# An edge goes through both sorts of a graph kernel in four 16-bit numbers instead of five

## The chip, the cores and the metric

The kernel runs on one core of a Trainium2 chip. The metric is the device time of one execution in microseconds (us). The core has five engines that run side by side and meet through semaphores: TensorE (PE, with its weight loads, PEld), VectorE (DVE), ScalarE (ACT), GpSimd (POOL) and SyncE (SP), and 16 DMA engines behind them.

## The reference

A graph with 3125 nodes of 256 features and 53125 weighted edges goes through two layers:

```python
# layer 0, on x after layer norm and relu; its result is added to x
# (layer 1 likewise on the new x)
msg_fwd = w * x[col, :c_half]
x_fwd = segment_sum(msg_fwd, row, num_segments=n) / clip(deg_row, 1.0)
msg_bwd = w * x[row, c_half:]
x_bwd = segment_sum(msg_bwd, col, num_segments=n) / clip(deg_col, 1.0)
out = concatenate([x_fwd, x_bwd], axis=-1)
...
# layer 1: graph attention, eight heads and one output layer
h = x @ W.T + b
e = exp(-leaky_relu((h @ a[:d])[src] + (h @ a[d:])[dst]))
h_prime = segment_sum(e[:, None] * h[dst], src, num_segments=N)
```

Layer 0 needs the edges ordered by source (S) and ordered by destination (D); layer 1 uses the order by source again. The kernel makes both orders itself.

## The kernel before, in words

Nodes lie in 25 tiles of 128 rows. The edges lie on 128 partitions in 420 columns. In sorted order they stand in 464 chunks of 128 edges (232 groups of 256), and each group belongs to one node tile.

**The sort.** A counting sort gives every edge a position, that is a chunk and a lane (a partition) in it. Then the numbers of each edge are carried there by TensorE: for a column of 128 edges a one-hot matrix by lane, multiplied by a number of the edge, is the stationary side; a one-hot matrix by chunk is the moving side; the product is added up in PSUM, where after all 420 columns each place [lane, chunk] holds the number of the one edge that went there. Before, an edge has five such numbers: the float32 weight split into three bf16 parts (`w_part`, summed in `bank[0]`), half the other node's index (`half_index`, in `bank[1]`), and the index's odd bit with the row in the tile (`odd_and_lo`, in `bank[2]`).

The columns go in batches of ten, 42 batches to a sort part, and there are four parts: each order is cut into a first half of 224 chunks and a second one of 240. For each batch

- DVE (`place_batch`) compares lanes (L1070), compares chunks (L1071, as wide as the part), multiplies the lane one-hot by the three weight parts (L1075, three operations) and by the half index for six of the ten columns (L1077);
- ACT (`place_fields`) multiplies the lane one-hot by `odd_and_lo` for ten columns (L510) and by the half index for the other four (L513, `ACT_COLS`);
- PE (`place`) does five matmuls per column: L756 three times, L757 and L758, 50 in all.

The one-hots of a batch lie in one of two ring slots (`RING`; the profile shows the tiles as scratch, and as sort_ring with the end of rows_near). DVE may write a slot when PE has finished with it (`col_free`), ACT starts on `lane_ready`, PE on `col_ready` and `fields_ready`.

After a part, `merge` (L1085 to L1089) turns the sums in PSUM into `s_idx` (the row to gather), `s_w` (its weight) and `s_lo` (its row in the tile), and signals `edges_sorted`, for which POOL waits.

**The gather loops.** Layer 0 has two phases, by source and by destination, each with 116 steps of four chunks. Per step POOL sends four indirect DMAs (L404) that fetch 128 rows each into one of 16 slots; ACT scales the rows by the weights (`scale_rows`, L522); DVE makes the one-hots of the next step (`one_hots`, L1095) and adds the sums of an earlier one into the tile (`add_sums`, L1103, twice); PE sums the rows (`sum_rows`, L770, eight passes a step).

**Where the parts lie.** Part 0 (S, 224 chunks) runs alone before the first gather, with the normalisation of x and the positions of the order D between its batches. Part 1 (S, 240) is woven into steps 0 to 51 of the first phase, part 2 (D, 224) into steps 56 to 107 of it, and part 3 (D, 240) into steps 0 to 51 of the second phase. 42 batches are spread over 52 steps (`SPREAD`), so ten steps have none. From step 52 of the second phase no sort runs; the dense work of layer 1 starts towards its end.

The order on each engine is written out by hand in program order; there is no planner. In the prologue DVE splits the keys and finds the positions (`first_positions`, `set_positions`, L1036), POOL makes the fields of the edges (`weight_parts`, `index_fields`, L449 to L452).

## Time and profile before

| what | us |
|---|---|
| median of 3 runs | 3403.02 (3402.63 to 3412.17) |
| profiled execution, own time | 3402.89 |
| its span in the profile | 3401.0 |
| PE busy | 2456.3 (72%) |
| DVE busy | 2032.7 (60%) |
| POOL busy | 1933.9 (57%) |
| ACT busy | 1755.9 (52%) |
| mean granted TensorE clock | 0.816 of full speed |

The stages of the span: prologue to 61.6 us, sort part 0 to 313.3, the first phase of gathers to 1024.6 with parts 1 and 2 in it, the second phase to about 1738 with part 3 in its first half; then layer 1. Busy shares are means over all of these. A figure like [4.99 <-remote] in a row of the timeline is the engine's idle time before the instruction and what the profile holds to have ended it; "remote" is something that it could not name. An "x3" says that a row joins three equal instructions one behind the other. Matmuls overlap: the distance from one to the next is their cost, not their length.

### The profile page before, as it was taken

To read this page: it belongs to the slowest core of one execution; us is meant where nothing else is said; L and a number is where in the kernel's file an instruction comes from. 1 tells how busy PE (TensorE), PEld (TensorE's weight loads), DVE (VectorE), ACT (ScalarE), POOL (GpSimd) and SP (SyncE) were. 2 spreads that over 40 slices of the span, in tenths; PEclk is the share of its full clock that TensorE was granted. 3 is DMA by queue.
4 is the path that set the end of the run, shared out by engine and by line. 5 is a ranking of instruction groups with operands and counts; after the bars stand their busy time and mean duration, and the time that the engine had idled before them with its cause. 6 is when DMAs were issued, how large, how long until landed. Compare 5 with 4: busy or idle time off the path is not lost. (4 is left out here: it accounts for less than half of the span.)

```text
span 3401.0 us, 49916 instructions
## 1 busy us (share of the span) xinstructions
PE 2456.3 (72%) x16596; PEld 1847.8 (54%) x16596; DVE 2032.7 (60%) x4366; ACT 1755.9 (52%) x5175; POOL 1933.9 (57%) x2009
## 2 busy tenths in 40 slices
PE   7898889788886998544476777777775666656563
PEld 3787788678875887433343333333334444444442
DVE  7997778678766787321355666566667233323336
ACT  2786677667765777322233434344438344444444
POOL 1002666666666666666635566556547466666664
PEclk7998899889887999655588888888887777777776
DMA  1010111111132111211355565555550233333335
GB/s 58 1 40 15 42 44 44 44 44 44 44 42 45 44 44 44 54 46 47 47 115 165 159 172 162 157 164 162 165 127 19 81 89 88 90 91 88 89 91 77
DMA packets 114897, 270.70 MB, mean 80 GB/s; under 512 B 34543, under 2 KB 51670, under 8 KB 114646
## 3 DMA queue, kind: packets, MB, share of 16 engines
q0 software_dynamic: 89088, 245.53, 29.9%
q1 hardware_dynamic: 25558, 21.98, 2.0%
q8 instruction: 139, 2.28, 0.3%
q14 instruction: 112, 0.92, 0.1%
HBM read 250.96 MB, written 16.42 MB: 79 GB/s over the span
## 5 line engine op out<-in xcount | busy, mean ns | idle before, releaser
L404 POOL DMA_INDIRECT rows_near<-table_a,s_idx_S x464 | 470.7, 1015 | 301.5 <-issue 112.8
L404 POOL DMA_INDIRECT given<-table,s_idx_S x464 | 446.0, 961 | 308.2 <-DVE scratch L1294 129.6
L404 POOL DMA_INDIRECT rows_near<-table,s_idx_S x464 | 446.9, 963 | 276.2 <-issue 124.4
L1103 DVE TENSOR_TENSOR work<-work,bank 128x129 f32 (+2 forms) x928 | 390.7, 421 | 336.7 <-remote 152.2
L404 POOL DMA_INDIRECT rows_near<-table_b,s_idx_D x464 | 453.9, 978 | 238.8 <-issue 106.8
L770 PE MATMUL bank<-rows_near,oh 128*128 128x129 f32 x1856 | 343.8, 330 | 230.2 <-issue 118.4
L895 PE MATMUL bank<-scratch,oh 128*128 128x512 f32 x928 | 491.8, 679 | 4.8 <-issue 3.0
L756 PE MATMUL bank<-scratch 128*128 128x224 bf16 (+1 forms) x2520 | 421.6, 276 | 58.9 <-issue 32.3
L770 PEld LDWEIGHTS bank<-rows_near,oh 128*128 128x128 f32 x1856 | 288.4, 231 | 269.5 <-issue 221.6
L605 ACT ACTIVATE e_att<-lrelu 128x32 f32<-128x32 f32 (+1 forms) x232 | 50.0, 215 | 742.9 <-DVE lrelu L1283 482.4
L756 PE MATMUL bank<-rows_near,sort_ring 128*128 128x224 bf16 (+1 forms) x2520 | 405.6, 270 | 30.8 <-issue 22.4
L880 PE MATMUL bank<-sort_ring,scratch 128*128 x2784 | 160.9, 170 | 339.4 <-ACT scratch L601 307.1
L880 PEld LDWEIGHTS bank<-sort_ring,scratch 128*128 128x128 bf16 x2784 | 140.1, 100 | 472.0 <-issue 453.5
L510 ACT ACTIVATE scratch<-scratch,given 128x128 bf16<-128x128 bf16 x840 | 286.1, 388 | 187.9 <-DVE scratch L1070 182.9
L510 ACT ACTIVATE sort_ring<-sort_ring,given 128x128 bf16<-128x128 bf16 x840 | 286.5, 388 | 158.9 <-DVE sort_ring L1070 150.4
L895 PEld LDWEIGHTS bank<-scratch,oh 128*128 128x128 f32 x928 | 194.3, 221 | 215.0 <-issue 184.1
L756 PEld LDWEIGHTS bank<-scratch 128*128 128x128 bf16 x2520 | 254.3, 103 | 100.7 <-issue 69.0
L592 ACT ACTIVATE scratch<-iota_f,s_lo_S 128x128 f32<-128x128 f32 x928 | 293.5, 389 | 20.0 <-PE bank L851 15.4
L756 PEld LDWEIGHTS bank<-rows_near,sort_ring 128*128 128x128 bf16 x2520 | 249.2, 100 | 60.9 <-issue 36.6
L522 ACT ACTIVATE rows_near<-rows_near,s_w_D 128x128 f32<-128x128 f32 x464 | 163.3, 394 | 221.1 <-DMA rows_near<-table_b,s_idx_D 198.4
L758 PE MATMUL bank<-scratch 128*128 128x224 bf16 (+1 forms) x840 | 232.1, 276 | 13.5 <-issue 13.4
L757 PE MATMUL bank<-scratch 128*128 128x224 bf16 (+1 forms) x840 | 231.9, 276 | 13.5 <-issue 13.4
(217 smaller groups left out, 4611.8 us busy)
## 6 DMA issues: line engine op xcount, KB each, us to landing
rows_near<-table_a,s_idx_S POOLq DMA_INDIRECT x464
rows_near<-table_b,s_idx_D POOLq DMA_INDIRECT x464
rows_near<-table,s_idx_S POOLq DMA_INDIRECT x464
given<-table,s_idx_S POOLq DMA_INDIRECT x464
table<-scratch SPq DMA_DIRECT2D x25, 260.0 KB, 2.0
table<-scratch SPq DMA_DIRECT2D x25, 128.5 KB, 2.9
xs<-in_x SPq DMA_DIRECT2D x1, 3072.0 KB
out_x<-scratch SPq DMA_DIRECT2D x24, 128.0 KB, 1.7
```

What stands on the lines that cost most here:

```text
L404: nc.gpsimd.indirect_dma_start(out=to, out_offset=None, in_=table[:, :], in_offset=bass.IndirectOffsetOnAxis(ap=s_idx[order][:, c:c + 1], ...
L510: last = nc.scalar.activation(oh_i2[n % RING][:, j, :], oh_lane[n % RING][:, j, :], ACT.Copy, scale=odd_and_lo[o][:, c:c + 1])
L522: nc.scalar.activation(rows0[:, slot, 0:HALF], rows0[:, slot, 0:HALF], ACT.Copy, scale=s_w[o][:, c:c + 1]).then_inc(rows_scaled, 1)
L592: last = nc.scalar.activation(off_by[:, side + k, :], iota_f[:, 0:P], ACT.Abs, scale=-1.0, bias=s_lo["S"][:, bass.ds(q * QUAD + k, 1)])
L605: nc.scalar.activation(e_att[:, u % 2, 0:QUAD * heads], lrelu[:, u % 2, 0:QUAD * heads], ACT.Exp, scale=-1.0).then_inc(e_ready[o], 1)
L756: nc.tensor.matmul(bank[0][:, at:to], oh_w[n % RING][f][:, j, :], chunks, start=start and f == 0, stop=stop and f == 2)
L757: nc.tensor.matmul(bank[1][:, at:to], oh_i1[n % RING][:, j, :], chunks, start=start, stop=stop)
L758: last = nc.tensor.matmul(bank[2][:, at:to], oh_i2[n % RING][:, j, :], chunks, start=start, stop=stop)
L770: nc.tensor.matmul(sum0(g), oh[:, slot, :], rows0[:, slot, :], start=(k % GP == 0), stop=(k % GP == GP - 1)).then_inc(chunks_summed, 1)
L880: last = nc.tensor.matmul(bank[2 + u % 2][:, k * heads:(k + 1) * heads], ohT[:, u % 2, k * P:(k + 1) * P], s_parts[:, f, bass.ds(tiles[k / ...
L895: mm = nc.tensor.matmul(bank[4 + u % 2 * 2 + k // GP][:, 0:width], lanes, rows, start=(k % GP == 0), stop=(k % GP == GP - 1))
L1103: v.tensor_add(a, a, psum).then_inc(sum_free[o], 1)
```

## The change

An edge's numbers become four: the upper 16 bits of the weight as a bf16 as they are (`w_coded[0]`), and three fp16 numbers with 12 bits each: the lower 12 bits of the weight (`w_coded[1]`), the other node's index (`node_coded`), and the row in the tile with the four weight bits left over (`row_mid_f`). A 12-bit number is coded by adding 2^13 (`CODE`) to it and reading the 16 bits as an fp16; after the sums, `merge` takes the bits out of the float32 in PSUM with shifts and masks. So a batch has two weight products instead of three on DVE and four matmuls per column instead of five on PE; the low code is summed in `bank[7]`, and the users of that bank during the sort of the positions move to `bank[5]` and `bank[6]`. `merge` has seven operations instead of five. In part 0 ACT does the node product for three columns instead of four and DVE for seven instead of six. `weight_parts` (seven linked operations on POOL) becomes `weight_codes` (three), `index_fields` goes from four to five, and DVE's bit operations from three for each order to three ahead of the first (two of them for the weight) and one ahead of the second.

```diff
...
 BATCHES = COLS // BATCH
-ACT_COLS = 4
+CODE = 1 << 13
+ACT_COLS = (3, 4, 4, 4)
...
 RING = 2
-FIELDS = 6 * P
+FIELDS = 5 * P
...
         nat_w = given[:, 2, :]
-        half_f = {"S": given[:, 2, :], "D": given[:, 1, :]}
+        node_f = {"S": given[:, 2, :], "D": given[:, 1, :]}
         def pairs(row, dt):
             return given[:, row, :].bitcast(dt).rearrange("p (c two) -> p c two", two=2)
-        bits = [prep[:, 0:COLS], prep[:, COLS:2 * COLS], given[:, 14, :].bitcast(I32)]
-        w_part = [pairs(3 + f, BF16) for f in range(3)]
+        row_bits, w_low, w_mid = prep[:, 0:COLS], prep[:, COLS:2 * COLS], given[:, 14, :].bitcast(I32)
+        w_coded = [pairs(3, BF16), pairs(4, FP16)]
+        row_coded = given[:, 5, :].bitcast(U16)[:, 0:COLS]
...
         chunk = {"S": pairs(7, FP16), "D": pairs(11, FP16)}
-        half_index = {"S": pairs(8, FP16), "D": pairs(12, FP16)}
-        odd_and_lo = {"S": given[:, 9, :], "D": given[:, 13, :]}
+        node_coded = {"S": pairs(8, FP16), "D": pairs(12, FP16)}
+        row_mid_f = {"S": given[:, 9, :], "D": given[:, 13, :]}
...
         oh_lane = [ring_field(r, 0) for r in range(RING)]
-        oh_w = [[ring_field(r, 1 + f) for f in range(3)] for r in range(RING)]
-        oh_i2 = [ring_field(r, 4) for r in range(RING)]
-        oh_i1 = [ring_field(r, 5, FP16) for r in range(RING)]
+        oh_w = [[ring_field(r, 1), ring_field(r, 2, FP16)] for r in range(RING)]
+        oh_row = [ring_field(r, 3, FP16) for r in range(RING)]
+        oh_node = [ring_field(r, 4, FP16) for r in range(RING)]
...
         q_out = [sem(f"q_out{i}") for i in range(4)]
-        rank_banks = (bank[6:8], bank[4:8])
+        rank_banks = (bank[6:8], bank[4:7])
         def batch_after(step):
...
             def both(a):
                 return a.unsqueeze(2).to_broadcast([P, COLS, 2])
-            def weight_parts():
-                a, b = given[:, 10, :], given[:, 11, :]
-                link(g.tensor_copy(w_part[0], both(nat_w[:, :])))
-                link(g.tensor_copy(a, w_part[0][:, :, 0]))
-                link(g.tensor_tensor(a, nat_w[:, :], a, ALU.subtract))
-                link(g.tensor_copy(w_part[1], both(a)))
-                link(g.tensor_copy(b, w_part[1][:, :, 0]))
-                link(g.tensor_tensor(b, a, b, ALU.subtract))
-                link(g.tensor_copy(w_part[2], both(b)))
-
-            def index_fields(o, n):
+            def weight_codes():
+                g.tensor_copy(pairs(3, U16), nat_w.bitcast(U16).rearrange("p (c two) -> p c two", two=2)[:, :, 1:2].to_broadcast([P, COLS, 2]))
+                pool.wait_ge(bits_made, 1)
+                g.tensor_scalar(pairs(4, U16), both(w_low), float(CODE), None, ALU.add)
+                link(g.tensor_scalar(w_mid, w_mid, float(CODE + 16), None, ALU.add))
+
+            def index_fields(o, n, other):
                 pool.wait_ge(bits_made, n)
-                g.tensor_copy(half_index[o], both(bits[0]))
-                g.tensor_copy(half_f[o], bits[0])
-                link(g.tensor_tensor(bits[1], bits[1], bits[2], ALU.add))
-                g.tensor_scalar(odd_and_lo[o], bits[1], 1.0, None, ALU.add).then_inc(fields_made, 1)
+                link(g.tensor_scalar(node_coded[o].bitcast(U16), both(other), float(CODE), None, ALU.add))
+                g.tensor_copy(node_f[o], node_coded[o][:, :, 0])
+                link(g.tensor_tensor(row_bits, row_bits, w_mid, ALU.add))
+                link(g.tensor_copy(row_coded, row_bits))
+                g.tensor_copy(row_mid_f[o], row_coded.bitcast(FP16)).then_inc(fields_made, 1)
             pool.wait_ge(q_edges["w"], 32)
-            weight_parts()
-            index_fields("S", 1)
+            weight_codes()
+            index_fields("S", 1, nat["dst"])
...
                 nc.gpsimd.memset(work[:, t:t + BLOCK, C:HD], 0.0).then_inc(acc_zeroed, 1)
-            index_fields("D", 2)
+            index_fields("D", 2, nat["src"])
...
                     c = b * BATCH + j
-                    last = nc.scalar.activation(oh_i2[n % RING][:, j, :], oh_lane[n % RING][:, j, :], ACT.Copy,
-                                                scale=odd_and_lo[o][:, c:c + 1])
-                    if j < ACT_COLS:
-                        last = nc.scalar.activation(oh_i1[n % RING][:, j, :], oh_lane[n % RING][:, j, :], ACT.Copy,
-                                                    scale=half_f[o][:, c:c + 1])
+                    last = nc.scalar.activation(oh_row[n % RING][:, j, :], oh_lane[n % RING][:, j, :], ACT.Copy,
+                                                scale=row_mid_f[o][:, c:c + 1])
+                    if j < ACT_COLS[part]:
+                        last = nc.scalar.activation(oh_node[n % RING][:, j, :], oh_lane[n % RING][:, j, :], ACT.Copy,
+                                                    scale=node_f[o][:, c:c + 1])
...
             def scale_rows(o, phase, q):
...
             def tile_totals(n):
                 pe.wait_ge(columns_added, n + 1)
-                nc.tensor.matmul(bank[7][:, 0:T], summed[:, COLS - 1:COLS].to_broadcast([T, P]), ident[0:T, 0:T],
+                nc.tensor.matmul(bank[6][:, COLS:COLS + T], summed[:, COLS - 1:COLS].to_broadcast([T, P]), ident[0:T, 0:T],
...
             def rank_tile(n, t, mask):
...
                 for j in range(2):
-                    last = nc.tensor.matmul(bank[7][0:1, (2 + j) * P:(3 + j) * P], tile_of[:, j:j + 1], ident[:, :],
+                    last = nc.tensor.matmul(bank[5][0:1, j * P:(j + 1) * P], tile_of[:, j:j + 1], ident[:, :],
...
                     chunks = oh_chunk[n % RING][:, j, 0:to - at]
-                    for f in range(3):
-                        nc.tensor.matmul(bank[0][:, at:to], oh_w[n % RING][f][:, j, :], chunks, start=start and f == 0, stop=stop and f == 2)
-                    nc.tensor.matmul(bank[1][:, at:to], oh_i1[n % RING][:, j, :], chunks, start=start, stop=stop)
-                    last = nc.tensor.matmul(bank[2][:, at:to], oh_i2[n % RING][:, j, :], chunks, start=start, stop=stop)
+                    for f, w_bank in enumerate((bank[0], bank[7])):
+                        nc.tensor.matmul(w_bank[:, at:to], oh_w[n % RING][f][:, j, :], chunks, start=start, stop=stop)
+                    nc.tensor.matmul(bank[1][:, at:to], oh_node[n % RING][:, j, :], chunks, start=start, stop=stop)
+                    last = nc.tensor.matmul(bank[2][:, at:to], oh_row[n % RING][:, j, :], chunks, start=start, stop=stop)
...
             def sum_rows(o, phase, q):
...
                 rank_tile(0, t, in_tile[:, t, :])
+            pe.wait_ge(w_evac, 1)
             tile_row(0)
-            pe.wait_ge(w_evac, 1)
...
                 link(v.tensor_copy(tile_no, lo_i[:, :]))
-            def index_bits(key, other):
-
-                v.tensor_scalar(bits[0], other, 1, None, ALU.logical_shift_right)
-                v.tensor_scalar(bits[1], other, 1, 7, ALU.bitwise_and, ALU.logical_shift_left)
-                v.tensor_scalar(bits[2], key, P - 1, None, ALU.bitwise_and).then_inc(bits_made, 1)
+            def weight_bits():
+
+                w = nat_w.bitcast(I32)
+                v.tensor_scalar(w_low, w, (1 << 12) - 1, None, ALU.bitwise_and)
+                v.tensor_scalar(w_mid, w, 12, 15, ALU.logical_shift_right, ALU.bitwise_and)
+
+            def index_bits(key):
+
+                v.tensor_scalar(row_bits, key, P - 1, 4, ALU.bitwise_and, ALU.logical_shift_left).then_inc(bits_made, 1)
             def mask_tile(t, mask):
...
             def first_positions(n):
                 dve.wait_ge(offsets, n + 1)
-                link(v.tensor_scalar(cap[:, :], bank[7][:, 0:T], float(GP * P - 1), None, ALU.add))
+                link(v.tensor_scalar(cap[:, :], bank[6][:, COLS:COLS + T], float(GP * P - 1), None, ALU.add))
...
                 dve.wait_ge(tiles_in_row, n + 1)
-                v.tensor_copy(group_tile[o][0:1, TILE_AT:], bank[7][0:1, 2 * P:2 * P + GROUPS])
+                v.tensor_copy(group_tile[o][0:1, TILE_AT:], bank[5][0:1, 0:GROUPS])
             def place_batch(part, o, h, b):
...
                 dve.wait_ge(lane_ready, n + 1)
-                for f in range(3):
-                    v.tensor_tensor(two(oh_w[slot][f]), two(oh_lane[slot]), along(w_part[f], P), ALU.mult)
-                skip = ACT_COLS
-                v.tensor_tensor(two(oh_i1[slot][:, skip:, :]), two(oh_lane[slot][:, skip:, :]), along(half_index[o], P, skip),
+                for f in range(2):
+                    v.tensor_tensor(two(oh_w[slot][f]), two(oh_lane[slot]), along(w_coded[f], P), ALU.mult)
+                skip = ACT_COLS[part]
+                v.tensor_tensor(two(oh_node[slot][:, skip:, :]), two(oh_lane[slot][:, skip:, :]), along(node_coded[o], P, skip),
...
             def merge(part, o, h):
                 at, to = CUT[h], CUT[h + 1]
-                odd, node = s_odd[:, 0:to - at], s_node[:, 0:to - at]
+                high, low, node, row = [a[:, at:to].bitcast(I32) for a in (bank[0], bank[7], bank[1], bank[2])]
+                s_bits, s_mid = s_odd[:, 0:to - at].bitcast(I32), s_node[:, 0:to - at].bitcast(I32)
                 dve.wait_ge(col_free, RING + (part + 1) * BATCHES)
-                link(v.tensor_scalar(node, bank[2][:, at:to], -1.0, None, ALU.add))
-                link(v.tensor_scalar(odd, node, float(P), None, ALU.is_ge))
-                v.scalar_tensor_tensor(out=s_idx[o][:, at:to], in0=bank[1][:, at:to], scalar=2.0, in1=odd, op0=ALU.mult, op1=ALU.add)
-                v.tensor_copy(s_w[o][:, at:to], bank[0][:, at:to])
-                link(v.scalar_tensor_tensor(out=s_lo[o][:, at:to], in0=odd, scalar=-float(P), in1=node, op0=ALU.mult, op1=ALU.add))
+                v.tensor_scalar(s_idx[o][:, at:to], node, 13, (1 << 12) - 1, ALU.logical_shift_right, ALU.bitwise_and)
+                link(v.tensor_scalar(s_mid, row, 17, 255, ALU.logical_shift_right, ALU.bitwise_and))
+                v.tensor_scalar(s_bits, row, 1, 15 << 12, ALU.logical_shift_right, ALU.bitwise_and)
+                link(v.tensor_scalar(s_lo[o][:, at:to], s_mid, -1.0, None, ALU.add))
+                link(v.tensor_scalar(s_mid, low, 13, (1 << 12) - 1, ALU.logical_shift_right, ALU.bitwise_and))
+                link(v.tensor_tensor(s_bits, s_bits, s_mid, ALU.bitwise_or))
+                link(v.tensor_tensor(s_w[o][:, at:to].bitcast(I32), s_bits, high, ALU.bitwise_or))
...
             def one_hots(o, phase, q):
...
             dve.wait_ge(q_edges["dst"], 32)
-            index_bits(nat["src"], nat["dst"])
+            dve.wait_ge(q_edges["w"], 32)
+            weight_bits()
+            index_bits(nat["src"])
...
                     add_columns(1)
-                    index_bits(nat["dst"], nat["src"])
+                    index_bits(nat["dst"])
...
                 if b == 16:
```

## Rows read from the trace of the kernel before

**Rows 1.** Stretches: length, busy PE, PEld, DVE, ACT, POOL (instructions), clock, DMA share, GB/s.

```profile
61.60:160.00 98.40, 86.65 (x808) 77.30 (x808) 95.52 (x192) 69.75 (x228) 12.32 (x9) 0.94 0.01 1
160.00:245.00 85.00, 78.91 (x706) 67.32 (x704) 82.47 (x135) 68.31 (x214) 0.00 (x0) 0.98 0.10 28
245.00:313.40 68.40, 65.78 (x673) 63.19 (x670) 60.85 (x82) 52.16 (x175) 2.81 (x1) 1.00 0.06 16
313.40:660.00 346.60, 297.13 (x2524) 263.22 (x2524) 260.86 (x415) 243.07 (x812) 224.53 (x224) 0.91 0.18 44
683.00:1004.00 321.00, 280.91 (x2487) 258.59 (x2485) 248.22 (x398) 233.82 (x784) 214.69 (x208) 0.90 0.19 44
1034.00:1371.00 337.00, 296.12 (x2524) 263.57 (x2524) 258.70 (x407) 242.03 (x808) 220.05 (x219) 0.92 0.18 44
1371.00:1580.00 209.00, 94.42 (x306) 69.99 (x305) 55.66 (x132) 57.91 (x146) 138.95 (x146) 0.52 0.20 49
```

**Rows 2.** Timeline of POOL: first gathers after the merge of part 1.

```profile
660.71 0.94 POOL L404 DMA_INDIRECT rows_near<-table_a,s_idx_S  x1 [3.31 <-DVEq L1090]
661.96 0.94 POOL L404 DMA_INDIRECT rows_near<-table_a,s_idx_S  x1 [0.31 <-issue]
```

**Rows 3.** Timeline of DVE late in part 0: start us, length us, operation.

```profile
241.73 0.81 DVE L1070 TENSOR_TENSOR sort_ring<-bank,given 128x1280 bf16<-128x1280 bf16 x1
...
243.69 2.28 DVE L1075 TENSOR_TENSOR sort_ring<-sort_ring,given 128x1280 bf16<-128x1280 bf16 x3
245.89 0.55 DVE L1077 TENSOR_TENSOR sort_ring<-sort_ring,given 128x768 f16<-128x768 bf16 x1
246.77 0.82 DVE L1070 TENSOR_TENSOR scratch<-bank,given 128x1280 bf16<-128x1280 bf16 x1 [0.33 <-PE bank L758]
```

**Rows 4.** Timeline of ACT beside the gathers, part 1.

```profile
610.16 0.40 ACT L510 ACTIVATE scratch<-scratch,given 128x128 bf16<-128x128 bf16 x1 [0.84 <-DVE scratch L1070]
...
612.51 1.84 ACT L510 ACTIVATE scratch<-scratch,given 128x128 bf16<-128x128 bf16 x6
614.26 2.43 ACT L522 ACTIVATE rows_near<-rows_near,s_w_S 128x128 f32<-128x128 f32 x8
```

**Rows 5.** Timeline of PE, part 1: lower clock, then higher.

```profile
332.78 0.80 PE L756 MATMUL bank<-scratch 128*128 128x240 bf16 x3
333.38 0.40 PE L757 MATMUL bank<-scratch 128*128 128x240 bf16 x1
...
349.58 1.94 PE L770 MATMUL bank<-rows_near,oh 128*128 128x129 f32 x8
...
585.36 0.47 PE L756 MATMUL bank<-scratch 128*128 128x240 bf16 x3
585.67 0.27 PE L757 MATMUL bank<-scratch 128*128 128x240 bf16 x1
```

**Rows 6.** Timeline of DVE, part 1: one batch, then a stop.

```profile
592.06 0.82 DVE L1070 TENSOR_TENSOR scratch<-bank,given 128x1280 bf16<-128x1280 bf16 x1
...
597.81 0.29 DVE L1103 TENSOR_TENSOR work<-work,bank 128x129 f32 x1 [0.15 <-DVE work L1103]
603.10 0.82 DVE L1070 TENSOR_TENSOR sort_ring<-bank,given 128x1280 bf16<-128x1280 bf16 x1 [4.99 <-remote]
```

**Rows 7.** Line L1070 from 340 to 650: instructions, idle time before them.

```profile
L1070 DVE TENSOR_TENSOR sort_ring<-bank,given x20: 816/824/825, 357.7 to 646.3; 128x1280 bf16<-128x1280 bf16 x20
...
  remote: 44.1, 9
```

**Rows 8.** Timeline of DVE: the merge after part 1.

```profile
658.59 0.41 DVE L1085 TENSOR_SCALAR scratch<-bank 128x240 f32<-128x240 f32 x1 [7.49 <-PE bank L758]
659.03 0.28 DVE L1086 TENSOR_SCALAR scratch<-scratch 128x240 f32<-128x240 f32 x1
```

**Rows 9.** Timeline of the prologue: POOL, DVE.

```profile
23.59 1.28 POOL L452 TENSOR_SCALAR given<-scratch 128x420 f32<-128x420 int32 x1
...
33.41 0.63 DVE L1036 COPY_PREDICATED scratch<-scratch,bank 128x420 f32<-128x420 uint16 x1 [4.93 <-PE bank L706]
```

## The prediction

> **What bounds the kernel now.** I read the busy table by stretches first [rows 1]. Each row gives its stretch, its length, the busy time of PE, PEld, DVE, ACT and POOL with their instructions, the clock granted to TensorE, the share of the DMA engines and GB/s. The reader is to see three regimes. In the first three rows (sort part 0, alone, 61.6 to 313.4) nothing is gathered. DVE is busy 82.47 of 85.00 us, 97%, between 160 and 245, and falls to 60.85 of 68.40 behind that while the clock stands at 1.00. The next three rows are the coupled parts: sort part 1, 2 and 3 beside the gathers of layer 0. No engine is full: PE has 297 of 347, DVE 261, ACT 243, POOL 225 with 224 gathers. The last row is the same gather loop with no sort beside it.
>
> Then I read the rate of the gathers out of the same rows, as the length over POOL's instructions: 346.6/224 = 1.547 us, 321/208 = 1.543, 337/219 = 1.539 with a sort beside them, 209/146 = 1.43 without one. Two gathers that wait for nothing follow at 661.96 − 660.71 = 1.25 us [rows 2]. So POOL's own pace isn't what sets the coupled parts, and the sort costs them some 0.11 us per gather above the stage without it.
>
> Third, the order of the instructions inside a batch. Late in part 0 two lane comparisons start 5.04 us apart (241.73, 246.77), and the second waits 0.33 us for PE's last matmul of the batch two before it [rows 3]: the two ring slots, not DVE, set the pace there. ACT starts a batch 0.84 us after its slot's lane comparison and then issues an operation every 1.75/6 = 0.292 us (612.51 to 614.26) [rows 4]. PE sends matmuls 0.31/3 = 0.10 us apart at the higher clock and 0.60/3 = 0.20 at the lower one [rows 5]. So a slot is held 0.84 + 14 × 0.292 + 50 × 0.10 = 9.9 us, and two slots give one batch per 5.0 us, as seen.
>
> In the coupled parts a batch with its step's one-hots and sums occupies DVE from 592.06 to 598.10, 6.04 us without a gap; then, at a step that has no batch, DVE stands 4.99 us before its next lane comparison, until something that the profile calls remote [rows 6]. Part 1 has 9 such stops, 44.1 us together [rows 7]. 42 batches of 6.04, ten steps without one at some 1.2, and 44.1 make 310 us for 52 steps, 1.49 per gather; merge and start make up the rest to 1.55.
>
> **The change part by part.** *One of three weight products goes.* Three take 2.28 us, so one is 0.76 [rows 3]. *One of five matmuls per column goes:* ten per batch at 0.10, 1.0 us of PE. *ACT does three node products instead of four in part 0 alone,* so 0.29 us less per batch there, and DVE does one column more: six take 0.55 and ten 0.76, so a column is worth 0.05; bounds 0 and 0.55/6 = 0.09.
>
> Part 0: its last stretch, 68.4 us at 5.04, holds 13 batches bound by the ring; the other 29 are DVE's. DVE's lose 0.76 − 0.05 = 0.71 each, 20.6 us. The ring's lose (0.29 + 1.0)/2 = 0.65 each, 8.4 us. Together **−29 us**. Were all 42 of the one or of the other kind, it would be 27 or 30. The new batch of DVE, some 5.3 us, still lies above the ring's 4.3 to 4.4, so the first group can't be caught by the ring.
>
> Coupled parts: DVE's batch falls from 6.04 to 5.28. ACT keeps 14 × 0.292 = 4.1 and four row scalings of 2.43/8 = 0.30 [rows 4], 5.3 us; POOL needs 4 × 1.25 = 5.0; PE loses 1.0. So by the step sum the batch goes to 5.3, 42 × 0.76 = 32 us per part or 0.153 per gather, and the pace to 1.39. Against it stands the last of [rows 1]: with no sort at all the loop runs at 1.43, at a clock of 0.52, since the same remote stops and a slower PE hold it. The two neighbours of the new pace are 1.39 and 1.43. I take 1.42, nearer to the measured stage, as I see no reason why a stage with a sort should run much faster than one without; the sort keeps PE's clock up, so a little below it is possible. That is 0.127 × 224 + 0.123 × 208 + 0.119 × 219 = 28.4 + 25.6 + 26.1 = **−80 us**. At 1.39 it is −100; at 1.48, where half the step sum is lost to the stops, −41. The fourth part of the reckoning, the steps without a sort, isn't touched.
>
> Merge: five DVE operations become seven. Two linked ones start 659.03 − 658.59 = 0.44 us apart [rows 8], and POOL stands 3.31 us waiting for this chain [rows 2], so it lies on the path: 2 × 0.44 × 4 = **+3.5 us**; bounds 0 and twice that, as the new chain has more links.
>
> Prologue, all at nothing. POOL's field building after the bits is at most eight operations of 420 or 840 numbers; the costliest such row is 1.28 us [rows 9], so 10 us from about 21, done by 32, and the first reader is part 0's first batch at 61.6 [rows 1]. Without that cover it would cost the whole 10. DVE has the same number of bit operations before part 0; its positions wait 4.93 us for PE in any case until 33.41 [rows 9], which hides any slowing of the chain ahead of them up to that. The new wait for the weights on DVE stands where POOL's wait for the same load stood. The totals and the tile row move to other PSUM banks, and the low code accumulates in bank 7, with no wait that isn't already over; bound, 0 to 1 us.
>
> Sum against the profiled execution (3402.9 us; span 3401.0 and 1.9 around it; the median shown is 3403.0, so they are one): 3403 − 29 − 80 + 3.5 = **3297 us**.
>
> **The clock, a rule weighed.** Over 160 to 245 PE has 6 us idle in short pieces with the clock at 0.98, and without a sort it has half its time idle at 0.52 [rows 1]; the coupled parts stand at 0.90 to 0.92. The Trainium skill, "TensorE: Matmul & The Clock Gate", section "HAM oscillation — how this bites in real kernels", says that idle gaps of PE between bursts of matmuls send its clock back to half, and that the next burst starts cold. By that rule taking matmuls away from a loop can make those left slower, and this is the third rival below; the trace agrees as far as the stage without a sort goes.
>
> **Rivals.**
>
> *The stops vanish (chance 0.13).* They may be the late end of PE's queue; with 1.0 us per batch less PE may catch up and POOL's own 1.25 would rule: 0.297 × 224 + 0.293 × 208 + 0.289 × 219 = −191, so 3403 − 29 − 191 + 3.5 = 3187 us. For it: PE is the busiest engine there. Against it: the loop without a sort doesn't reach 1.25.
>
> *The coupled parts don't answer (0.25).* Part 2 is 224 wide, part 1 is 240: 42 × 50 matmuls of 16 columns fewer and a shorter chunk comparison, yet 1.543 against 1.547 [rows 1]. If the steps are paced by the gathers' round and the stops, the parts stay: 3403 − 29 + 3.5 = 3377 us. Against it: DVE's 6.04 without a gap, which the width hardly changes and this change does.
>
> *PE's clock falls in the coupled parts (0.06), the one on the other side.* With a fifth less work PE idles in them as in the stage without a sort. At the lower level a part takes 42 × 40 × 0.20 + 52 × 1.94 = 437 us of PE (1.94 for the eight passes of a step's sums [rows 5]) against a mean of 335 now: +102 × 3 − 25 = 3684 us if it stays there throughout. At full clock the work is half, 218; it decides against the rest of the gain once the mean clock is below 218/(335 + 8.5) = 0.64. Against it: 0.98 in 160 to 245 with short idles.
>
> **How the numbers follow.** The forecast has 0.56, its own range 3278 (pace 1.39) to 3336 (1.48). For 8 in 10 the range takes in the parts that don't answer (3377) and goes down half of the way from 1.39 toward 1.25, to 3220; out stay the third rival and most of the first, 0.17. This kernel's measurements can tell about 0.3%, 10 us, from nothing. Faster by more than that: the forecast, the first rival and nearly all of the second (26 us), 0.91. Within it, 0.03: the second with a mishap of 16 us or more, or the third near its turning point. Slower 0.06.
>
> **What the profile after would show.** Part 0 shorter by 27 to 30 us, with two weight products per batch and DVE still near 97% busy in its middle. Coupled parts: POOL's time per gather at 1.39 to 1.48, DVE's batch at 5.3, the clock above 0.8; stops of 5 us before the lane comparison still some nine per part. If they go and the pace is 1.25 to 1.30, the first rival holds; if they lengthen and the pace stays at 1.54, the second; if the granted clock is under 0.64 there, the third. The merge chain longer by about 0.9 us at POOL's wait. Wrong would make the forecast above all what those remote stops are: I know their place and size, not their cause.

## The result and the profile after

The changed kernel takes 3356.41 us (median of 10, 3352.06 to 3361.42) against 3402.83 for the kernel before (10 runs beside them): a ratio of 0.9865, interval 0.9849 to 0.9881, or 46 us less (41 to 51). The profiled execution takes 3356.84 us, its span 3355.0. The time lies inside the range that was given and on the side that was given; the gain is 46 of the 106 us that were forecast. Its places, from the start of the named operation in both traces:

| stretch | before | after | difference | forecast |
|---|---|---|---|---|
| start to first lane comparison | 61.6 | 65.0 | +3.4 | 0 |
| part 0, to its merge | 251.7 | 224.4 | −27.3 | −29 |
| part 1, merge to merge | 345.3 | 340.6 | −4.7 | −28 + 0.9 |
| part 2, merge to merge | 344.4 | 341.6 | −2.8 | −26 + 0.9 |
| part 3, merge to merge | 368.2 | 361.1 | −7.1 | −26 + 0.9 |
| all the rest, the last merge in it | 2031.7 | 2024.1 | −7.6 | +0.9 |

I take the first and the last row for chance: the first lane comparison came between 61.0 and 65.3 us in the 14 profiles of this study, at 65.0 in a kernel with the old prologue and at 61.0 in one with the new, and from the last sum of layer 0 to the end the same code took 1619 to 1661 us in them (1619 to 1625 on one chip, 1646 to 1661 on the others).

The rows of the parts must not be read as the gain of the phases. From its first sum to its last, the first phase took 711.2 us before and 712.7 after, the second 703.3 and 689.4: what parts 1 and 2 gained by an earlier merge, the first phase did not keep.

The stretches of the changed kernel, with the columns of [rows 1]:

```profile
160.00:225.00 65.00, 58.74 (x514) 48.80 (x513) 62.35 (x102) 55.16 (x171) 0.00 (x0) 0.99 0.03 10
225.00:289.40 64.40, 57.68 (x575) 53.74 (x572) 57.20 (x76) 52.81 (x176) 2.81 (x1) 1.00 0.16 44
289.40:630.00 340.60, 258.19 (x2104) 223.15 (x2104) 230.59 (x370) 242.64 (x811) 219.35 (x224) 0.90 0.18 44
630.00:971.60 341.60, 254.69 (x2128) 226.65 (x2128) 231.57 (x386) 242.55 (x811) 231.11 (x224) 0.88 0.19 44
992.00:1333.00 341.00, 259.85 (x2118) 225.13 (x2117) 230.67 (x372) 244.49 (x817) 218.60 (x225) 0.89 0.20 45
1336.00:1520.00 184.00, 84.38 (x280) 63.62 (x280) 50.30 (x118) 51.70 (x130) 124.89 (x132) 0.53 0.20 51
```

In the coupled parts PE and DVE lost about 40 and 30 us of work each, and the stretches hardly moved: 1.52 us per gather against 1.54 to 1.55. The clock stayed at 0.88 to 0.90.

DVE late in part 0, beside [rows 3]:

```profile
226.80 0.81 DVE L1073 TENSOR_TENSOR sort_ring<-bank,given 128x1280 bf16<-128x1280 bf16 x1
...
228.76 1.55 DVE L1078 TENSOR_TENSOR sort_ring<-sort_ring,given 128x1280 bf16<-128x1280 bf16 x2
230.23 0.62 DVE L1080 TENSOR_TENSOR sort_ring<-sort_ring,given 128x896 f16<-128x896 bf16 x1
231.21 0.82 DVE L1073 TENSOR_TENSOR scratch<-bank,given 128x1280 bf16<-128x1280 bf16 x1 [0.36 <-PE bank L757]
...
235.73 0.82 DVE L1073 TENSOR_TENSOR sort_ring<-bank,given 128x1280 bf16<-128x1280 bf16 x1 [0.47 <-PE bank L757]
```

Two products take 1.55 where three took 2.28, the node product of seven columns 0.62 where six took 0.55, and the ring gives a batch per 4.4 to 4.5 us where it gave 5.04.

DVE beside the gathers, beside [rows 6]: the lane comparisons into slots "scratch", "sort_ring" and again "scratch", and what is ahead of the third.

```profile
400.48 0.82 DVE L1073 TENSOR_TENSOR scratch<-bank,given 128x1280 bf16<-128x1280 bf16 x1
...
406.65 0.82 DVE L1073 TENSOR_TENSOR sort_ring<-bank,given 128x1280 bf16<-128x1280 bf16 x1
...
411.67 0.29 DVE L1109 TENSOR_TENSOR work<-work,bank 128x129 f32 x1 [0.15 <-DVE work L1109]
417.55 0.83 DVE L1073 TENSOR_TENSOR scratch<-bank,given 128x1280 bf16<-128x1280 bf16 x1 [5.58 <-remote]
```

The batch with its step is down to 5.3 us of DVE's time (406.65 to 411.96), as worked out, and DVE waits the rest away. Its waits of this kind (those put down to "remote") from 330 to 630, 300 us of part 1, beside the 310 us of [rows 7]; nine long ones have become 19:

```profile
L1073 DVE TENSOR_TENSOR sort_ring<-bank,given x20: 816/823/825, 332.7 to 617.8; 128x1280 bf16<-128x1280 bf16 x20
...
  remote: 57.9, 19
```

What the slot waits for, from PE's timeline of the same time:

```profile
409.66 0.27 PE L757 MATMUL bank<-scratch 128*128 128x240 bf16 x1
409.76 1.06 PE L769 MATMUL bank<-rows_near,oh 128*128 128x129 f32 x8
411.85 0.36 PE L755 MATMUL bank<-rows_near,sort_ring 128*128 128x240 bf16 x2 [1.02 <-ACT sort_ring L509]
...
413.96 0.26 PE L755 MATMUL bank<-rows_near,sort_ring 128*128 128x240 bf16 x1 [0.36 <-issue]
...
417.52 0.26 PE L755 MATMUL bank<-rows_near,sort_ring 128*128 128x240 bf16 x1 [0.94 <-issue]
```

The last matmul that reads slot "scratch" is recorded at 409.66 and DVE may write the slot at 417.55, 7.6 us later; from 413 on PE's records come in small groups with holes that nothing explains. These holes lie in the middle of a batch, where PE waits for no other engine. From 330 to 630 such holes of over 0.15 us between two matmuls of one batch come to 23 us; beside SyncE's copies, below, there are none from 300 to 532. The Trainium skill, "Perfetto Trace Analysis", section "Tensor Engine Instruction (MATMUL, LD_WEIGHTS)", says that the end which the profile gives a matmul is worked out from its size, while its semaphore goes up only when PSUM has acknowledged the write. The trace agrees in that the release comes behind the recorded end, here by 7.6 us; the record alone would have PE done. DVE itself isn't kept from starting by a gather: its lane comparison of 406.65 starts beside the gather of 405.99, which lasts to 406.93. And PE gets ScalarE's signal at 411.85, beside the gather of 411.37.

GpSimd at the same time, its gathers that waited (the ones between follow mostly at 1.25 us):

```profile
393.65 0.94 POOL L406 DMA_INDIRECT rows_near<-table_a,s_idx_S  x1 [1.41 <-remote]
...
399.81 0.94 POOL L406 DMA_INDIRECT rows_near<-table_a,s_idx_S  x1 [1.47 <-remote]
...
405.99 0.94 POOL L406 DMA_INDIRECT rows_near<-table_a,s_idx_S  x1 [1.10 <-PE bank L769]
...
417.82 0.94 POOL L406 DMA_INDIRECT rows_near<-table_a,s_idx_S  x1 [1.76 <-remote]
```

Four gathers, 5.0 us, and a pause: 6.16 us. Behind a step without a batch two steps' slots come free together, GpSimd sends eight in a row, and the round is 11.8. In both cases PE's results (DVE at 417.55, GpSimd at 417.82) come only once GpSimd has paused. That is a theory at this point; the experiments try it. The kernel before had the same rounds:

```profile
394.97 0.94 POOL L404 DMA_INDIRECT rows_near<-table_a,s_idx_S  x1 [1.29 <-PE bank L770]
...
401.20 0.94 POOL L404 DMA_INDIRECT rows_near<-table_a,s_idx_S  x1 [1.44 <-PE bank L770]
...
413.15 0.94 POOL L404 DMA_INDIRECT rows_near<-table_a,s_idx_S  x1 [1.69 <-remote]
```

They took 6.23 us with a batch and 11.95 with a step without one. The change took some 0.1 us from either.

The merge, beside [rows 8] and, for GpSimd, [rows 2]:

```profile
630.03 0.41 DVE L1089 TENSOR_SCALAR s_idx_S<-bank 128x240 int32<-128x240 int32 x1 [8.09 <-remote]
...
632.30 0.40 DVE L1095 TENSOR_TENSOR s_w_S<-scratch,bank 128x240 int32<-128x240 int32 x1
```

```profile
633.03 0.94 POOL L406 DMA_INDIRECT rows_near<-table_a,s_idx_S  x1 [4.11 <-DVEq L1096]
```

From the merge's first operation to the gather that waits for it: 3.00 us, against 2.12 before.

### The profile page after: what moved, and what is told of

It is laid out like the page before. It is cut to its first block and busy times, and to the rows that moved or that the text cites. A ratio compares the mean times of both kernels' runs of the same rounds, so it can differ in the third digit from the quotient of the medians.

```text
span 3355.0 us, 46351 instructions
## 1 busy us (share of the span) xinstructions
PE 2290.4 (68%) x14916; PEld 1683.4 (50%) x14916; DVE 1915.3 (57%) x4204; ACT 1744.4 (52%) x5133; POOL 1921.3 (57%) x2007
## 5 line engine op out<-in xcount | busy, mean ns | idle before, releaser
L406 POOL DMA_INDIRECT rows_near<-table_b,s_idx_D x464 | 447.0, 963 | 241.4 <-issue 100.8
L769 PE MATMUL bank<-rows_near,oh 128*128 128x129 f32 x1856 | 331.2, 329 | 236.2 <-issue 131.2
L755 PE MATMUL bank<-scratch 128*128 128x240 bf16 (+1 forms) x1680 | 330.8, 279 | 115.8 <-ACT scratch L509 59.4
L755 PE MATMUL bank<-rows_near,sort_ring 128*128 128x240 bf16 (+1 forms) x1680 | 321.8, 272 | 94.7 <-ACT sort_ring L509 51.2
L509 ACT ACTIVATE scratch<-scratch,given 128x128 f16<-128x128 bf16 x840 | 284.0, 387 | 180.9 <-DVE scratch L1073 169.1
L509 ACT ACTIVATE sort_ring<-sort_ring,given 128x128 f16<-128x128 bf16 x840 | 284.0, 388 | 141.2 <-DVE sort_ring L1073 140.3
L755 PEld LDWEIGHTS bank<-scratch 128*128 128x128 bf16 (+1 forms) x1680 | 166.8, 103 | 159.5 <-issue 130.2
L757 PE MATMUL bank<-scratch 128*128 128x224 bf16 (+1 forms) x840 | 234.8, 279 | 10.6 <-issue 10.5
L756 PE MATMUL bank<-scratch 128*128 128x224 bf16 (+1 forms) x840 | 234.9, 280 | 7.0 <-issue 7.0
L757 PE MATMUL bank<-rows_near,sort_ring 128*128 128x224 bf16 (+1 forms) x840 | 228.4, 272 | 4.5 <-issue 4.4
```

Of the source, the lines that this page charges most:

```text
L406: nc.gpsimd.indirect_dma_start(out=to, out_offset=None, in_=table[:, :], in_offset=bass.IndirectOffsetOnAxis(ap=s_idx[order][:, c:c + 1], ...
L509: last = nc.scalar.activation(oh_row[n % RING][:, j, :], oh_lane[n % RING][:, j, :], ACT.Copy, scale=row_mid_f[o][:, c:c + 1])
L755: nc.tensor.matmul(w_bank[:, at:to], oh_w[n % RING][f][:, j, :], chunks, start=start, stop=stop)
L756: nc.tensor.matmul(bank[1][:, at:to], oh_node[n % RING][:, j, :], chunks, start=start, stop=stop)
L757: last = nc.tensor.matmul(bank[2][:, at:to], oh_row[n % RING][:, j, :], chunks, start=start, stop=stop)
L769: nc.tensor.matmul(sum0(g), oh[:, slot, :], rows0[:, slot, :], start=(k % GP == 0), stop=(k % GP == GP - 1)).then_inc(chunks_summed, 1)
```

## The experiments

Theory G, formed from the rows above: while indirect gathers follow one another without a pause, PE's completions are held back, so a step beside the gathers lasts four gathers and a pause, whatever the sort costs. Theory R: the two ring slots work as one, since a slot is released only when PE begins the next batch. The third is the forecast's own, that the sort's work sets the step. All variants are of the changed kernel unless said otherwise. Chips differ (the kernel before took 3365 to 3419 us beside these runs), so times are compared as ratios to it, and lengths of parts directly (us, from merge to merge; part 0 from the first lane comparison). A variant without a ratio has one execution, and stands here for its trace:

| variant | part 0 | part 1 | part 2 | part 3 | ratio to before |
|---|---|---|---|---|---|
| before | 251.7 | 345.3 | 344.4 | 368.2 | 1 |
| changed | 224.4 | 340.6 | 341.6 | 361.1 | 0.9865 (0.9849 to 0.9881) |
| no gathers | 224.6 | 252.0 | 247.0 | 253.8 | |
| SyncE's copies, first phase | 225.6 | 244.5 | 247.1 | 344.7 | |
| the same, kernel before | 253.7 | 275.9 | 275.1 | 357.3 | |
| GpSimd's copies, first phase | 224.6 | 246.8 | 247.9 | 350.5 | |
| GpSimd's copies in two halves | 224.6 | 250.4 | 248.2 | 357.1 | |
| half of the gathers, first phase | 223.4 | 258.0 | 248.1 | 350.8 | |
| gathers of rows in order | 223.5 | 340.7 | 342.9 | 361.7 | |
| one column on ScalarE | 224.6 | 341.9 | 340.7 | 356.1 | 0.9896 (0.9870 to 0.9921) |
| coupled parts as before | 223.0 | 346.0 | 340.8 | 364.9 | 0.9915 (0.9890 to 0.9940) |
| part 0 as before | 251.2 | 341.3 | 341.7 | 362.9 | 0.9931 (0.9914 to 0.9947) |
| 42 batches on 42 steps | 224.5 | 284.0 | 339.6 | 364.4 | 0.9851 (0.9823 to 0.9879) |
| slots released by eight | 225.4 | 347.6 | 358.1 | 370.3 | 0.9999 (0.9982 to 1.0016) |

**No gathers.**

```diff
-                    gather(table, rows0[:, c % SLOTS, 0:HALF], order, c)
+                    if phase == 0 and c < SLOTS:
+                        gather(table, rows0[:, c % SLOTS, 0:HALF], order, c)
+                    else:
+                        pool.sem_inc(not_gathered, 1)
```

> The changed kernel with the indirect gathers of layer 0 left out after the first 16: GpSimd only increments a semaphore, the sums are made of rows that are already there. In the changed kernel a slot of the sort ring comes free some 7.1 us after PE began its batch (392.44 to 399.51), though its 40 matmuls end after 4.0 us. Theory G (PE's completions are held back while gathers run): without gathers the slot comes free within 0.5 us of the last matmul, the 5 us stops of DVE go, a batch takes about 5.3 us (ACT's 14 products and four scalings), and part 1 falls from 338 us to about 230 to 250. Theory R (the completion comes only once PE begins the next batch, whatever else runs, so that the two slots work as one): the batch stays at 6.1 and part 1 at 260 or more, with the same lag of some 3 us between the last matmul and the slot's release.

A batch took 5.23 us from lane comparison to lane comparison, the stops went, part 1 fell to 252 (230 to 250 were expected), and the kernel to 2810 us where the kernel before took 3365. Theory R is out: the same ring, the same order of PE's work, and the slot is free in time.

**SyncE's copies instead of gathers, in the changed kernel and in the one before.**

```diff
+            for c in range(CHUNKS):
+                if c in CUT:
+                    sp.wait_ge(edges_sorted, CUT.index(c) + 1)
+                sp.wait_ge(chunks_summed, c + 1)
+                sp.dma_start(rows0[:, c % SLOTS, 0:HALF], table_a[c % T * P:(c % T + 1) * P, :]).then_inc(copied[c % SLOTS], 16)
...
-            gather_layer0(0, "S", table_a)
```

> The changed kernel with the 464 gathers of the first phase (parts 1 and 2) replaced by plain copies of as many bytes, 128 rows of 512 bytes, sent by SyncE; the second phase gathers as before. The sums are of other rows. If it is the descriptor work of GpSimd that holds PE back, parts 1 and 2 become as fast as without gathers (a batch 5.3 us, part 1 about 230 to 260 us against 338) while part 3 stays at 340. If it is the bytes that land in the memory, parts 1 and 2 stay at about 338. If neither (theory R) the batch stays at 6.1.

> The kernel before with the gathers of the first phase replaced by SyncE's plain copies, as in the earlier run of the changed kernel (parts 1 and 2: 245 and 247 us from merge to merge, a batch 5.23). If the forecast's step sum was right and only hidden behind the gathers, the batch here takes 6.0 us and the parts 275 to 285 us: with the gathers' hold taken away the change is worth 30 to 35 us a part. If a batch beside copies doesn't depend on the fifth number, the parts take 245 as well.

Part 1 of the changed kernel with copies, and two lane comparisons in it:

```profile
289.00:532.00 243.00, 229.35 (x2101) 214.29 (x2102) 224.92 (x366) 238.46 (x812) 0.00 (x0) 0.98 0.22 62
```

```profile
399.90 0.82 DVE L1080 TENSOR_TENSOR sort_ring<-bank,given 128x1280 bf16<-128x1280 bf16 x1
...
405.13 0.82 DVE L1080 TENSOR_TENSOR scratch<-bank,given 128x1280 bf16<-128x1280 bf16 x1
```

As many bytes land, more of them per second (62 against 44 GB/s), and DVE goes from batch to batch in 5.23 us without a wait, ACT at 98% of the stretch. Part 3, whose gathers stayed, took 345. So it isn't the landing of the rows. In the kernel before the same copies leave 275.9 and 275.1 us: there the change is worth 31 and 28 us a part, against the 32 of the prediction's step sum. The step sum priced the sort rightly; the sort wasn't what set the pace.

**GpSimd's copies, whole and in halves.**

```diff
-                    gather(table, rows0[:, c % SLOTS, 0:HALF], order, c)
+                    if phase == 0:
+                        for p in range(0, P, P // 2):
+                            nc.gpsimd.dma_start(rows0[p:p + P // 2, c % SLOTS, 0:HALF], table[c % T * P + p:c % T * P + p + P // 2, :]).then_inc(gathered[c % SLOTS], 16)
```

> The changed kernel with the gathers of the first phase replaced by plain copies of the same 64 KB that GpSimd sends itself (SyncE sent them in the run before, and parts 1 and 2 fell from 338 to 245 us, a batch to 5.23 us). If the descriptor work of GpSimd, whatever it describes, holds PE's completions back, parts 1 and 2 stay near the gathers' 338 or scale with GpSimd's time per copy, with DVE's stops before the lane comparison. If it is the indirect form of the transfer that does it, they fall to 245 us as with SyncE.

> The changed kernel with each gather of the first phase replaced by two plain copies of 64 rows sent by GpSimd (one of 128 rows took it 0.53 us, and parts 1 and 2 took 247 us). If a copy costs GpSimd the same whatever its rows, it is busy 4.2 us of a step, nearly as with gathers (3.8 by the records, 5.0 start to start). If being busy with descriptors is what holds PE, DVE stops before the lane comparison and the parts go up to 290 to 340. If the indirect form does it, the parts stay at 245 to 250.

GpSimd's rows of 289 to 533 with halves:

```profile
289.00:533.00 244.00, 226.00 (x2040) 208.81 (x2038) 225.54 (x369) 231.63 (x789) 224.83 (x439) 0.96 0.21 60
```

GpSimd is busy 225 of 244 us (118 of 245 with whole copies), a larger share than with gathers (219 of 341), and the sort runs at full pace. So neither a busy GpSimd nor its queue holds PE; what is left is the indirect form.

**Half of the gathers, and gathers of rows in order.**

```diff
+                    if phase or c < SLOTS or c % 2:
                         gather(table, rows0[:, c % SLOTS, 0:HALF], order, c)
+                    else:
+                        pool.sem_inc(left_out, 1)
```

> The changed kernel with every second gather of the first phase left out (a semaphore increment in its place; the rows of those slots are old ones): two gathers of 1.25 us a step in parts 1 and 2. If PE's results wait for a pause of GpSimd, 2.5 us of gathers and the pause of some 1.2 fit into DVE's batch of 5.23, so the stops go and parts 1 and 2 fall from 341 us to 245 to 260. If each gather holds PE for a fixed time of its own, half of the hold stays: about 290. Part 3 stays at 340 in both.

```diff
-                    in_offset=bass.IndirectOffsetOnAxis(ap=s_idx[order][:, c:c + 1], axis=0),
+                    in_offset=bass.IndirectOffsetOnAxis(ap=row_i[:, 0:1] if table is table_a else s_idx[order][:, c:c + 1], axis=0),
```

> The changed kernel with every gather of the first phase fetching the same 128 neighbouring rows, in order, by the same indirect instruction (the sums are of those rows). If it is the indirect instruction as such that holds PE back when several follow one another, parts 1 and 2 stay at 341 us with the stops of 5.6 us. If it is the scattered reading of the table, they fall to 245 to 260 us as with the plain copies.

With half of them the parts came to 258 and 248, GpSimd busy 112 of 244 us: not half of the hold stayed, but next to none. With all of them on neighbouring rows nothing changed; its waits ahead of the lane comparison from 326 to 626, beside the 57.9 above:

```profile
L1073 DVE TENSOR_TENSOR sort_ring<-bank,given x20: 816/823/825, 328.0 to 613.2; 128x1280 bf16<-128x1280 bf16 x20
...
  remote: 57.9, 19
```

The hold belongs to indirect gathers that follow one another closely, and not to where the rows lie.

**One column on ScalarE.** `ACT_COLS = (3, 1, 1, 1)`.

> The changed kernel with ScalarE making the node product for one column instead of four in parts 1 to 3 (ACT 0.88 us less per batch, DVE some 0.15 more). If the chain slot free, lane comparison, ScalarE's products, PE's next batch sets the pace (each batch 5.1 us for the first two and 1.0 until the next release), the batch goes from 6.1 to 5.2 to 5.5 and the kernel loses 0.6 to 0.9 us times 126, 75 to 110 us: 3250 to 3280. If the gathers set the pace of the releases (theory G with POOL's four gathers of 1.25 us per step), it stays within 15 us of the changed kernel, 3340 to 3365.

0.9896 against 0.9865, with intervals that overlap: nothing gained. The chain through ACT isn't the pace either.

**Each half of the change undone.** A third product that nobody reads and the high weight's matmul twice, in the named parts; for part 0 also `ACT_COLS = (4, 4, 4, 4)`.

```diff
+                    if part > 0:
+                        nc.tensor.matmul(bank[0][:, at:to], oh_w[n % RING][0][:, j, :], chunks, start=start, stop=False)
...
+                if part > 0:
+                    v.tensor_tensor(two(third), two(oh_lane[slot]), along(w_coded[0], P), ALU.mult)
```

> The changed kernel with the third product on DVE and the fifth matmul of a column on PE put back in parts 1 to 3 alone (a product that nobody reads, the high weight summed twice, so the weights come out doubled). If the change's gain lies in part 0 almost alone, this is 10 to 20 us slower than the changed kernel (3366 to 3376) and some 30 faster than before. If the coupled parts gained what was forecast, it would be some 80 us slower than the changed kernel.

> The changed kernel with part 0 as before: the third product on DVE, the fifth matmul on PE and four columns of the node product on ScalarE, in part 0 alone (the high weight summed twice there, so those weights come out doubled). If part 0 carries the gain, part 0 grows by 24 to 28 us and the kernel keeps only 10 to 20 us of its gain over before (0.994 to 0.997 of it). If the profile's 26 us were chance, it would stay at 0.987.

Undoing the coupled parts costs 0.5% (0.9915 against 0.9865, 17 us, by the intervals 7 to 27), undoing part 0 costs 0.66% (22 us, by the intervals 14 to 30; part 0 itself grew by 26.8). The second kept 23 us of the gain where 10 to 20 were expected. So part 0 carries the larger share, 22 to 27 us of the gain, and the three coupled parts together some 12 (by the two phases) to 17.

**The steps without a batch.** `SPREAD = 42`.

> The changed kernel with a batch beside each of the first 42 steps of a part and none beside the last ten, in place of 42 spread over 52 (no step without a batch in between). If gathers pace the parts (four at 1.25 us, then a pause of 1.1 to 1.4 in which PE's results arrive; a step without a batch lets GpSimd send eight in a row, which is the 5 us stop), the stops go but each of the 42 steps still takes 6.1 to 6.2 us and the last ten 5.5 or so: a part 310 to 340 us, the kernel within 20 us of the changed one. If the stops were a loss of their own, each part loses nine times 5 us of them, and the kernel gets 100 to 135 us faster.

GpSimd's gathers that waited, between 403 and 423:

```profile
403.63 0.94 POOL L406 DMA_INDIRECT rows_near<-table_a,s_idx_S  x1 [1.46 <-remote]
...
409.81 0.94 POOL L406 DMA_INDIRECT rows_near<-table_a,s_idx_S  x1 [1.50 <-remote]
...
416.00 0.94 POOL L406 DMA_INDIRECT rows_near<-table_a,s_idx_S  x1 [1.50 <-remote]
```

Every step with a batch now takes 6.1 to 6.2 us, no wait ahead of a lane comparison from 330 to 569 is over 0.9 us, and the kernel is where it was (0.9851 against 0.9865, intervals that overlap). Part 1 takes 284 us, below the 310 to 340 that were expected, for its batches end ten steps earlier; the first phase, from its first sum to its last, takes 709.5 us against 712.7. The stops were no loss of their own: they are the time of four more gathers.

**Slots released by eight.**

```diff
-                    pool.wait_ge(chunks_summed, phase * CHUNKS + c + 1)
+                    if c % 8 == 0:
+                        pool.wait_ge(chunks_summed, phase * CHUNKS + c + 8)
```

> The changed kernel with GpSimd waiting for slots once in eight gathers instead of at each, in both phases of layer 0. If the parts are paced by gathers and pauses (now four at 1.25 us and a pause of 1.2, 6.15 us a step), two steps take 10.0 + 1.3 = 11.3 us instead of 12.3 wherever the sort keeps up; the sort gets its slots back only once in 11.3 us, and two slots then allow some 1.5 batches in that time where 1.6 are wanted, so the parts come out between 300 and 345 us, the kernel between 80 us faster and 10 slower than the changed one. If the release comes with the steps and not with the pauses, it is slower by up to 100 us, as GpSimd then sits idle for half of the steps.

```profile
403.62 0.94 POOL L406 DMA_INDIRECT rows_near<-table_a,s_idx_S  x1 [2.09 <-PE bank L770]
...
415.37 0.94 POOL L406 DMA_INDIRECT rows_near<-table_a,s_idx_S  x1 [1.81 <-remote]
...
427.71 0.94 POOL L406 DMA_INDIRECT rows_near<-table_a,s_idx_S  x1 [2.02 <-PE bank L770]
```

Two steps take 11.8 to 12.3 us instead of 12.3, and as the sort gets its slots back only that often, the parts are longer by 7 to 17 us: all that the change had gained is gone. That is outside what was expected of theory G (parts of 300 to 345 us, the kernel at most 10 us slower; it is 45). The size fits the other case, up to 100 us slower, but not its sign: GpSimd is idle 1.7 to 2.1 us in each round of eight gathers, and not for half of the steps. That the sort, which gets its slots back once in two steps, then sets the end would explain it, but no run shows it. No variant with the whole computation beat the changed kernel.

## Why the prediction was wrong

**Part 0** was right: −27.3 us where −29 were worked out, by DVE's product at 0.73 to 0.76 and the ring at 4.4 to 4.5.

**The merge** was right in size, +0.88 us in the one read, where 0.88 was worked out, and lies on GpSimd's path. **The prologue** and **the clock** were right: no difference outside the chance of 61.0 to 65.3, and 0.88 to 0.90 with a fifth of PE's sort work gone, so the third rival did not come about.

**The coupled parts** were wrong: −80 us forecast, −14.6 measured with the three merges in it, −17 without them. The step that failed is the sentence "So POOL's own pace isn't what sets the coupled parts", and with it the term worked out from it, that DVE's 0.76 us per batch comes off the step. It compared a mean of 1.54 us per gather with 1.25 and took the difference for time in which GpSimd was held up by the sort. In fact a step is four gathers at 1.25, 5.0 us, and some 1.15 more in which PE's results arrive: 6.15 us, 6.2 in the kernel before, so that a fifth number less for the sort moved it by under 0.1. DVE's 6.04 us without a gap lay just under it and looked like the limit; when it fell to 5.28 the step stayed, and DVE's work turned into waiting (idle 110 us of part 1's 341, against 86 of 347 before). From that the next choice followed, 1.42 as the nearest stage's pace: that stage has late results of PE too (below), with longer runs of gathers between pauses, and is no guide to what less sort work does.

The rival that the coupled parts don't answer (0.25, 3377 us) had the mechanism nearly in its words, "paced by the gathers' round and the stops", and its evidence, two widths with one pace, was the best row of all: 7% less matmul work had bought nothing. The prediction put against it that DVE had no gap, which is true of an engine at 6.04 beside a round of 6.2. The other rival, stops that vanish and GpSimd's 1.25 as the pace, had the right engine but the wrong sum: the pauses belong to the round and did not vanish with the sort's work. (Its price enters the lower end of the range: half of the way from 3278 to its 3187 is 3232 us, where the prediction has 3220. Nothing hangs on it.)

**What stays open.** The runs show what is needed for the hold (indirect gathers in close succession) and what isn't (landed bytes, scattered rows, a busy GpSimd, the sort's own ring). By what path an indirect gather keeps PE's results back, no run shows, nor whether only the signals come late or, as the holes in its batches suggest, PE's work itself. That PE's results arrive in the pause is read from the order of events in the rows and from the halved gathers; a pause put in by hand was not tried. And the pause isn't strictly needed. In the stage without a sort GpSimd sent 26 gathers without a pause from 1369.91 to 1401.31, though there are only 16 slots, so PE's releases reached it in between. DVE's sums in that run:

```profile
1389.36 0.73 DVE L1109 TENSOR_TENSOR work<-work,bank 128x129 f32 x2 [7.56 <-PE bank L769]
...
1406.93 0.72 DVE L1109 TENSOR_TENSOR work<-work,bank 128x129 f32 x2 [16.25 <-remote]
```

One result came amid the gathers after 7.56 us, the next after 16.25, behind GpSimd's pause, while PE's matmuls are recorded up to 1396.78. So gathers in a row make PE's results late and irregular there; in theory G's strict form, none before a pause, it does not hold for that stage.

## What to carry to other kernels

A mean pace above an engine's own pace doesn't show that the engine isn't the limit: cut the time into rounds and see whether run plus pause already fills the round. When two sums lie as close as 6.04 and 6.2, taking work out of the larger buys at most the difference, and out of the smaller next to nothing, so look in the trace before for a natural experiment (the same loop with a little less of that work) and give it the weight of a measurement. To price work beside a suspect, replace the suspect by something harmless of the same bytes, in both kernels.

## What the runs showed of the hardware

While indirect gathers of 64 KB are sent one behind the other at 1.25 us, PE's results reach the other engines late: a slot whose last matmul is recorded at 409.66 came free at 417.55, after eight gathers in a row, and PE's own matmuls had holes of 23 us in 300. Plain copies of the same size, sent by SyncE or by GpSimd (busy 225 of 244 us), don't. The Trainium skill, "SBUF — State Buffer", section "Who interferes with whom", says that a DMA does not contend with a compute engine; the plain copies agree (a batch 5.23 us beside 62 GB/s). Beside indirect gathers at 44 GB/s a step takes 6.15 us; whether that is contention or another path, no run shows. With all gathers of layer 0 but 16 gone, the kernel took 2810 us beside 3365 for the kernel before, of which the change is worth 46: gathers and hold together are worth some 510 us.
